# Zero fills, shared weights and batch 0's softplus chain in a one-core Mamba and MoE kernel

**Profile.** How to read it: one execution, slowest core, us unless ns; L and a number is a source line. 1 busy time by engine, 2 the same in 40 slices (tenths; PEclk the granted TensorE clock), 3 DMA queues, 4 the chain that set the end, 5 groups by cost and what they waited for, 6 DMA issues and landing times.

```text
span 871.6 us, 10742 instructions
## 1 busy us (share of the span) xinstructions
PE 721.4 (83%) x3360; PEld 430.4 (49%) x3360; DVE 554.3 (64%) x889; ACT 450.5 (52%) x743; POOL 547.0 (63%) x516
## 2 busy tenths in 40 slices
PE   3369667788689998779987879999799999998684
PEld 2145333444345545335544435444387777786431
DVE  5499899999999978899998999545000000000035
ACT  4879857898547779735667546230122222221113
POOL 3099599796869799587989957223524343442224
PEclk9779989999889999889999999999889999999897
DMA  9822001013011024001014200072349999998494
GB/s 302 282 77 61 26 25 55 31 39 97 25 24 37 2 61 134 26 24 37 13 48 121 60 2 1 0 265 123 79 150 340 329 331 343 326 341 284 88 352 168
DMA packets 45404, 111.79 MB, mean 128 GB/s; under 512 B 12736, under 2 KB 12736, under 8 KB 41264
## 3 DMA queue, kind: packets, MB, share of 16 engines
q1 hardware_dynamic: 38192, 100.74, 33.6%
q0 software_dynamic: 7168, 10.53, 5.4%
HBM read 88.55 MB, written 22.73 MB: 128 GB/s over the span
## 4 chain that ended last, share of the span: by engine, by line
PE 37%; POOL 17%; DVE 16%; DMA 9%; issue 9%; ACT 9%; SPq 0%; POOLq 0%; DVEq 0%; ACTq 0%
PE ps_sum L529 10%; POOL arena L1067 9%; PE ps_misc L434 9%; DVE arena L784 6%; PE ps_ht L409 5%; DMA arena<-x_rows,slots 5%; PE ps_ht L538 5%; PE ps_sum L486 4%; DVE y L794 2%; POOL slot_table L1097 2%; ACT ps_dA L599 2%; POOL xall L1081 2%; POOL rstd L1053 1%; DVE stat L771 1%; DMA b_rows<-xdbl 1%
## 5 line engine op out<-in xcount | busy, mean ns | idle before, releaser
L784 DVE TENSOR_TENSOR_SCAN arena<-ps_dA,arena 128x512 f32<-128x512 f32 x256 | 303.6, 1208 | 19.9 <-ACT ps_dA L599 8.9
L599 ACT ACTIVATE ps_dA<-arena,nA 128x512 f32<-128x512 f32 x256 | 177.5, 694 | 135.6 <-DVE arena L784 135.2
L409 PEld LDWEIGHTS ps_ht<-ident,arena 128*128 128x128 f32 x1024 | 125.0, 148 | 193.7 <-DVE arena L784 99.9
L409 PE MATMUL ps_ht<-ident,arena 128*128 128x128 f32 x1024 | 166.1, 288 | 65.3 <-DVE y L794 46.1
L1067 POOL TENSOR_TENSOR arena<-xnT,arena 128x512 f32<-128x512 f32 x128 | 162.3, 1293 | 31.1 <-DMA arena<-b_rows 21.9
L1067 POOL TENSOR_TENSOR arena<-arena 128x512 f32<-128x512 f32 x128 | 160.4, 1276 | 21.5 <-DVE arena L784 20.9
L486 PE MATMUL ps_sum<-arena,ident 128*128 128x512 f32 x256 | 137.0, 618 | 0.0
L1012 DVE TENSOR_TENSOR arena<-arena,ps_sum 128x192 f32<-128x192 f32 x32 | 11.3, 355 | 194.4 <-ACT arena L713 194.4
L529 PE MATMUL ps_sum<-arena 128*128 128x96 f32 x1024 | 124.4, 282 | 0.0
L529 PEld LDWEIGHTS ps_sum<-arena 128*128 128x128 f32 x1024 | 121.4, 198 | 0.5 <-issue 0.5
L1137 POOL DMA_INDIRECT ffn_rows<-arena,slots x32 | 45.6, 1426 | 110.2 <-ACT arena L720 100.6
(11 more groups left out here) (251 smaller groups left out, 834.8 us busy)
## 6 DMA issues: line engine op xcount, KB each, us to landing
arena<-in_wexp SPq DMA_DIRECT2D x32, 1536.0 KB, 8.9
arena<-b_rows SPq DMA_DIRECT2D x64, 256.0 KB, 3.2
xall<-in_x SPq DMA_DIRECT2D x4, 1024.0 KB, 7.2
ffn_rows<-y SPq DMA_DIRECT2D x1, 4096.0 KB, 19.4
x_rows<-nrm SPq DMA_DIRECT2D x4, 1024.0 KB, 5.0
ffn_rows<-shout SPq DMA_DIRECT2D x16, 256.0 KB, 2.1
arena<-ffn_rows SPq DMA_DIRECT2D x8, 512.0 KB, 12.1
out<-arena SPq DMA_DIRECT2D x8, 512.0 KB, 2.8
```

What stands on the lines that cost most here:

```text
L409: last = nc.tensor.transpose(dst[0:src(j).shape[1], j * width:j * width + k], src(j), ident[0:k, 0:k])
L599: nc.scalar.activation(ps_dA[u % DA_RING], delta[b % 2][:, dt, :], ACT.Exp, scale=nA[:, dt, n:n + 1]).then_inc(dA_ready, 1)
L784: nc.vector.tensor_tensor_scan(h[:, s % 2, dt], ps_dA[u % DA_RING], dbx[:, s % 2, dt, :], 0.0, ALU.mult, ALU.add).then_inc(h_ready, 1)
```

**Old kernel.**

| | before |
|---|---|
| median of 3 runs | 870.41 us (866.95 to 881.95) |
| profiled execution, its time | 873.37 us |
| its span | 871.6 us |
| busy: PE, DVE, POOL, ACT | 721.4, 554.3, 547.0, 450.5 us |
| first scan starts | 46.44 us |
| B store of batch 0, issue to landing, on the chain | 12.25 us |
| ScalarE table loads in Ln bursts | 8, 1283 ns each |
| ffn_rows<-y zero fill | 4096 KB, 19.4 us to landing |

**Task.**

```python
# x: (4, 512, 512); N = 16 states, 64 ranks, 32 experts, 4 chosen per token
xn = layernorm(x)
delta_raw, Bm, Cm = split(xn @ W_xproj.T, [64, 80])
delta = softplus(delta_raw @ W_dt.T + b_dt)
dA  = exp(delta[..., None] * -exp(A_log))
dBx = (delta * xn)[..., None] * Bm[:, :, None, :]
h_t = dA_t * h_(t-1) + dBx_t;  y_t = sum_n h_t * C_t      # scan over l
x1 = x + layernorm(y + xn * D_param)
x2 = layernorm(x1)
out = x1 + layernorm(routed_experts(x2) + (silu(x2 @ sg.T) * (x2 @ su.T)) @ sd.T)
```

**Patch.** The load of x's batch 0 becomes four loads, one for each tile. The zero fills, the fill of the slot table and the loads of the shared weights move behind the first B rows, one group a state in batch 0; the 4 MB fill becomes four of 1 MB. In batch 0, VectorE normalises two of four tiles, copies two of four xnT tiles and does the Relu; Exp follows Abs one tile behind on ScalarE; GpSimd and VectorE share the "+ 1"; GpSimd subtracts the correction from delta rather than VectorE from the log. ScalarE takes the four y tiles in the first scan slots instead of before them. In all batches the four Ln stand in four slots instead of one, with the table set that holds exp and Ln loaded at the start and again ahead of the Ln of batches 2 and 3. GpSimd computes the last batch's 1/sigma later.

```diff
-                uses.append(((name, c, i), at, at + length, max(at + length, at - (4 * n + j) + 4 * m + k), range(8 if free else 2)))
+                emptied_at = 4 * N + i if (name, c) == ("yi", 0) else max(at + length, at - (4 * n + j) + 4 * m + k)
+                banks = [4 + i] if (name, c) == ("yi", 0) else range(8 if free else 2)
+                uses.append(((name, c, i), at, at + length, emptied_at, banks))
...
-        x_loaded = [sem(f"x_loaded{b}") for b in range(B)]
+        x_loaded = [sem(f"x_loaded{b}") for b in range(1, B)]
+        tile_loaded = [sem(f"tile_loaded{t}") for t in range(TT)]
...
-            sp.dma_start(xall[:, 0], xv[0]).then_inc(x_loaded[0], 16)
+            for t in range(TT):
+                sp.dma_start(xall[:, 0, t], xv[0, :, t]).then_inc(tile_loaded[t], 16)
...
-                sp.dma_start(xall[:, b], xv[b]).then_inc(x_loaded[b], 16)
-            sp.dma_start(wsg[:], sgT.rearrange("(t p) i -> p t i", p=P)).then_inc(shared_loaded, 16)
-            sp.dma_start(wsu[:], suT.rearrange("(t p) i -> p t i", p=P)).then_inc(shared_loaded, 16)
-            sp.dma_start(wsd[:], sdT.rearrange("(t p) d -> p t d", p=P)).then_inc(shared_loaded, 16)
-            sp.wait_ge(dve_const, 2)
-            sp.wait_ge(pool_const, 4)
-            sp.dma_start(x2_rows[T:T + CAP, :], y[0:CAP, 1, 0, :]).then_inc(filled, 16)
-            for k in range(2):
-                sp.dma_start(ffn_rows[k][T:T + CAP, :], y[0:CAP, 1, 0, :]).then_inc(filled, 16)
-            sp.dma_start(ffn_rows[1][0:T, :].rearrange("(t p) d -> p t d", p=P),
-                         y[:, 1, 0, :].unsqueeze(1).to_broadcast([P, B * TT, D])).then_inc(filled, 16)
-            sp.dma_start(slot_table.rearrange("(e c) k -> c e k", c=CAP), slots[:]).then_inc(filled, 16)
+                sp.dma_start(xall[:, b], xv[b]).then_inc(x_loaded[b - 1], 16)
+            def fill(n):
+                if n == 0:
+                    sp.wait_ge(dve_const, 2)
+                    sp.wait_ge(pool_const, 4)
+                    sp.dma_start(x2_rows[T:T + CAP, :], y[0:CAP, 1, 0, :]).then_inc(filled, 16)
+                    for k in range(2):
+                        sp.dma_start(ffn_rows[k][T:T + CAP, :], y[0:CAP, 1, 0, :]).then_inc(filled, 16)
+                    sp.dma_start(slot_table.rearrange("(e c) k -> c e k", c=CAP), slots[:]).then_inc(filled, 16)
+                if n < B:
+                    sp.dma_start(ffn_rows[1][n * L:(n + 1) * L, :].rearrange("(t p) d -> p t d", p=P),
+                                 y[:, 1, 0, :].unsqueeze(1).to_broadcast([P, TT, D])).then_inc(filled, 16)
+                elif n < B + 3:
+                    to, of = ((wsg, sgT), (wsu, suT), (wsd, sdT))[n - B]
+                    sp.dma_start(to[:], of.rearrange("(t p) i -> p t i", p=P)).then_inc(shared_loaded, 16)
...
+                if b == 0:
+                    fill(n)
...
+                else:
+                    wait_taken(pe, "yi", 0, u)
+                if o < 2:
+                    wait_taken(pe, "yi", 0, 2 + o)
...
-                    normalise("x", b, j, xall[:, b, j], nrm[:, j, :], xn_ready)
-                if n == 1:
+                    if b > 0 or j < 2:
+                        normalise("x", b, j, xall[:, b, j], nrm[:, j, :], xn_ready)
+                if n == 1 and (b > 0 or j % 2 == 0):
...
-                if n == 5:
+                if n == 5 and b > 0:
-                        act.wait_ge(filled, 80)
+                        act.wait_ge(filled, 128)
-                    nc.scalar.activation(delta[b % 2][:, j, :], ps("draw", b, j), ACT.Relu, bias=bdt[:, j:j + 1]).then_inc(taken("draw", b, j), 1)
-                if n == 7:
-                    act.wait_ge(abs_ready, 4 * b + j + 1)
-                    nc.scalar.activation(soft[:, j], onep[:, j], ACT.Exp, scale=-1.0).then_inc(exp_ready, 1)
-                if n == 8:
+                    if b > 0:
+                        nc.scalar.activation(delta[b % 2][:, j, :], ps("draw", b, j), ACT.Relu, bias=bdt[:, j:j + 1]).then_inc(taken("draw", b, j), 1)
+                for i in ([j] if n == 7 else []) if b > 0 else [j - 1] if n == 4 and j >= 1 else [3] if (n, j) == (5, 0) else []:
+                    act.wait_ge(abs_ready, 4 * b + i + 1)
+                    nc.scalar.activation(soft[:, i], onep[:, i], ACT.Exp, scale=-1.0).then_inc(exp_ready, 1)
+                if n == 8 and b > 0:
-                if n == 9 and j == 0:
-                    for i in range(DT):
-                        act.wait_ge(corr_ready, 4 * b + i + 1)
-                        nc.scalar.activation(soft[:, i], soft[:, i], ACT.Ln, bias=1.0).then_inc(ln_ready, 1)
+                if n == 9:
+                    act.wait_ge(corr_ready, 4 * b + j + 1)
+                    if j == 0 and b > 1:
+                        nc.scalar.preload_act_table_set("natural_log_exp_and_others")
+                    nc.scalar.activation(soft[:, j], soft[:, j], ACT.Ln, bias=1.0).then_inc(ln_ready, 1)
...
+            nc.scalar.preload_act_table_set("natural_log_exp_and_others")
...
+                if (b, n) == (0, 0):
+                    take(("yi", 0, j), y[:, 0, j], ps("yi", 0, j))
...
+                if b == 0 and n == 1 and j == 0:
+                    dve.wait_ge(rstd_ready, NORM["x", 0] + 1)
+                    for i in (2, 3):
+                        nc.vector.tensor_scalar(nrm[:, i, :], xall[:, 0, i], rstd[:, 0, i:i + 1], shift[:, 0, i:i + 1], ALU.mult, ALU.add).then_inc(xn_ready, 1)
+                if b == 0 and n == 2 and j < 2:
+                    nc.vector.tensor_copy(xnT[0][:, 2 * j + 1, :], wait_full(dve, "xnT", 0, 2 * j + 1)).then_inc(taken("xnT", 0, 2 * j + 1), 1)
-                    if j == 0:
-                        dve.wait_ge(x_loaded[n], 16)
+                    if n == 0:
+                        dve.wait_ge(tile_loaded[j], 16)
+                    elif j == 0:
+                        dve.wait_ge(x_loaded[n - 1], 16)
+                if b == 0 and n == 4:
+                    dve.wait_ge(abs_ready, j + 1)
+                    nc.vector.tensor_scalar(delta[0][:, j, :], wait_full(dve, "draw", 0, j), bdt[:, j:j + 1], 0.0, ALU.add, ALU.max).then_inc(taken("draw", 0, j), 1)
+                if b == 0 and n == 8 and j >= 2:
+                    dve.wait_ge(exp_ready, j + 1)
+                    nc.vector.tensor_scalar(onep[:, j], soft[:, j], 1.0, None, ALU.add).then_inc(onep_ready, 1)
...
-                    nc.vector.tensor_tensor(soft[:, j], soft[:, j], onep[:, j], ALU.subtract).then_inc(log1p_ready, 1)
...
-                if b == 0 and n < B and j == 3:
+                if b == 0 and n < 3 and j == 3:
+                if b == 0 and n == 8 and j < 2:
+                    pool.wait_ge(exp_ready, j + 1)
+                    nc.gpsimd.tensor_scalar(onep[:, j, :], soft[:, j], 1.0, None, ALU.add).then_inc(onep_ready, 1)
+                if b == 0 and n == 9:
+                    pool.wait_ge(corr_ready, j + 1)
+                    wait_taken(pool, "draw", 0, j)
+                    nc.gpsimd.tensor_tensor(delta[0][:, j, :], delta[0][:, j, :], onep[:, j], ALU.subtract).then_inc(log1p_ready, 1)
+                if (b, n, j) == (1, 9, 0):
+                    root(3, NORM["x", 3])
...
-                            pool.wait_ge(filled, 80)
+                            pool.wait_ge(filled, 128)
```

**After the run.** Change in run time: -0.96%.

| | before | after |
|---|---|---|
| median of 20 runs each | 874.7 us (866.95 to 885.55) | 865.46 us (860.51 to 876.79) |
| ratio to before, 95% interval | | 0.9904 (0.988 to 0.9928) |
| span of the profiled execution | 871.6 us | 859.6 us |
| first scan starts | 46.44 us | 41.03 us |
| last scan starts | 544.62 us | 538.80 us |

The kernel is faster by about 1% (8.4 us of 874.7 by the ratio); 1.6% was forecast. Of the 12.0 us between the two profiled spans 5.8 had been won when the last scan started (544.62 - 538.80; the scans of the kernel before go on to there, not to about 440 us). The rest lies behind the scans, mostly in the expert loop, whose instructions the change leaves alone. From the first gather of the experts to the end, the traces of before, after and the six experiments have 240.4 to 252.6 us with no order by kernel, so this rest isn't put down to the change.

What follows compares the result with a forecast made beforehand. The prediction took batch 0's front, its B store queued behind the zero fills, to bound the kernel at the start. 870.4 less 8.5 for the front and 5.5 for Ln gave 856.4 us; predicted 856 us, range 847 to 864.

Steps and rivals of the forecast that it cites:

- 8.5 for the front of batch 0: Front of batch 0: first scan 11 us earlier, about 2.5 us lost again in the first slots, net 8.5 us.
- The B store leaves the path: Front of batch 0: with the fills behind, the store takes about 3 us, so B rows lie in SBUF near 29 us.
- The softplus chain hidden under the store, with several us to spare: Batch 0 before the change: last Ln ends at 38.44 us, first dxd at 39.06, while the first scan waits until 46.44.
- The first scan at 35.5 us, half a us behind the first product: Front of batch 0: GpSimd's subtractions end near 34 us, first product at 35, first scan near 35.5, 11 us earlier.
- 2.5 us lost again in the first slots: First scan slots: ScalarE also takes four y tiles, 0.6 us each, between exponentials, losing about 2.5 us.
- Ln, 5.5 us: Batches 1 to 3: one Ln per slot gives back about 2.5 us a batch, less for 2 and 3; 5.5 in all.
- Later B rows beside the fills, nothing lost: Later B rows share the queue with the fills but have three slots of lead; nothing lost was expected.
- The slower outcome of 888 us: Fills and slot-table issue delay B rows some 8 us a slot over four slots, giving 888 us; slower by over 2%: 0.03.

**Why the prediction had the direction right and the gain too large.**

The forecast was 856 us (range 847 to 864), as 870.4 less 8.5 for the front of batch 0 and 5.5 for the Ln of the later batches. Measured were 865.46 us, outside the range, against 874.7 for the kernel before: 8.4 us won by the ratio (0.9904, interval 0.988 to 0.9928) where 14 were forecast. The 870.4 us that the sum starts from, the median of three runs, lay 4.3 us under that of twenty; taken off 870.4 the same gain would have given 862.0 us, inside the range. The gain itself is too small from either base. Both terms had the right sign and were too large.

**The main cause of the measured gain** is two things. The front of batch 0 has its B rows before they are wanted and has a quicker softplus, so the first scan starts at 41.03 us instead of 46.44, of which 4.1 us are left after the first slots. And batch 1's Ln has no table loads: within two scans the lead over the kernel before (how much sooner the same scan starts) grows by 2.82 us. With the Ln part of the change undone the kernel took 872.74 us and gained nothing behind the front; with the zero fills issued first again it took 872.85 us and gained nothing in the front.

**The B store leaves the path: right.** The store of batch 0's B took 12.25 us because it queued behind the zero fills; behind the change it is issued at 19.19 us and the spreads at 20.79 us, and the chain to the first scan has no DMA.

**The softplus chain hidden under the store, with several us to spare: wrong.** The forecast set the end of the first dxd (delta times x, which GpSimd's first product needs) at 39.06 us against the scan at 46.44. But in VectorE's program the first scan stands behind all four dxd, and the last of them ended at 45.22 us, 1.2 us ahead of it. With only the DMAs reordered the kernel took 876.24 us against 876.3, and its first scan started 1.22 us later.

**The first scan at 35.5 us, half a us behind the first product: wrong, by 5.5 us, and this is the step that failed.** The forecast added up GpSimd's work alone, four subtractions of 1.28 us and a product, and let the scan follow the product. For VectorE's eight additions and dxd it had no term. Up to the product it came out nearly right, partly by luck: the first Ln started at 26.37 us, not 28.5, and the four subtractions took 7.33 us from first start to last end (26.42 to 33.75), not 5.1, so they ended near the forecast 34 after all. The first product was over at 36.02 us. Then the first scan waited 5.01 us more for VectorE, whose three remaining pairs of addition and dxd took 6.80 us (34.30 to 41.10).

They were slow because they ran beside GpSimd. Between 25.66 and 41.03 us VectorE was busy 15.16 of 15.37 us, and seven of its operations took 1.49 to 1.64 us instead of 0.42 or 0.69: 1.07 + 2 x 0.94 + 4 x 0.95 = 6.75 us of waiting inside operations, counted as busy. Without it, as an estimate from these lengths, VectorE would have been through near 34.4 us, and the forecast scan would have been within reach. That GpSimd beside them is the cause was shown by a kernel that only makes GpSimd wait longer before its first product: the last three of these operations fell from 1.64 to 0.69 us, the three pairs took 3.98 us, and the stretch to the first scan, with the product now behind all four dxd, fell from 15.37 to 14.07 us. So 1.3 us of the miss were had back by experiment; that the waiting is also behind the rest is the estimate above, argued and not shown, as no kernel ran both engines side by side without it. With the products held and all of the softplus on VectorE the stretch was 14.00 us, no longer than 14.07: the six operations that had been moved to the idle GpSimd had brought this stretch nothing. In the kernel before, GpSimd stood idle for 21.93 us, waiting for B, while all four dxd ran at 0.69 us; those lengths did not hold once the wait was gone.

**2.5 us lost again in the first slots: right in kind, 1.3 us in size** (lead 5.41 us at the first scan, 4.10 at scan 36), where ScalarE takes the y tiles between exponentials. The kernel with only the DMAs reordered, which takes them before the scans, lost nothing there (-1.22 and -1.11 us). No run moved the y tiles alone.

**Ln, 5.5 us: mis-sized.** The forecast had 2.5 us at each of three batches, less where loads remain. Batch 1 gave 2.82 us. At batches 2 and 3 the lead rises by 1.4 us at the Ln and falls by 1.0 to 1.1 when the scans reach Tanh, which leaves 0.0 to 0.3 us a batch. Timeline of the kernel after at the first Tanh behind batch 2's Ln:

```profile
235.91 1.28 ACT L698 ACT_TABLE_LOAD   x1
...
237.20 0.60 ACT L698 ACTIVATE hs<-ps_misc 128x512 f32<-128x512 f32 x1
```

With the set for exp and Ln in place Tanh needs a load of its own, so a load that stood at the Ln burst (the four Ln in one slot) stands here instead. The forecast named this load but took 2.5 us a batch for the spreading of the four Ln. That part is nothing: with the Ln back in one slot and the loads as in the kernel after, batch 1 gave 2.81 us all the same, at 867.31 us. What was won is the loads saved, two at batch 1 and none in number at batches 2 and 3. Over the whole scan stage the Ln part is worth 3.3 to 3.9 us in four traces, and 1.7 in that of the kernel after.

**Later B rows beside the fills, nothing lost: right.** The slot-table fill, issued in 10.77 us before, takes 0.52 us at its new place. From 42.5 us on a spread and a 1 MB fill are issued together once a state (42.48 and 42.85 us, then 47.38 and 47.75), and up to the last scan no product of GpSimd waits for a B row in that trace. The slower outcome of 888 us did not come.

**What stays open.** The lead of the kernel after drops by 1.53 us at scan 84, is back at 6.98 us by scan 112 (while three other kernels with the Ln part, whose lead did not drop, gained 0.3 us), and drops by 1.4 us for good late in batch 3. In the first, TensorE's clock is at half (granted clock 0.50, 1.2 GHz) for 3.4 us; busy time by stretch:

```profile
175.00:178.40 3.40, 3.40 (x8) 1.61 (x8) 3.37 (x10) 2.90 (x5) 3.40 (x3) 0.50 0.23 83
```

Its chain of waits runs through TensorE there (two matmuls 1.71 us), where the trace of before has GpSimd. The kernel with the Ln back in one slot and the sets named has the clock at half there too (granted clock 0.51 from 175.30 to 178.40 us) and the same drop (6.72 to 5.19 us). In the five other kernels the clock was full (1.00 from 175 to 179 us) and the lead did not drop. So clock and drop go together, but no run sets where the clock falls, and that the drops are its doing is argued, not shown. How much of the 8.4 us falls behind the scans is open too: the expert stage differs by up to 12 us between traces of unchanged instructions.

**What to carry to other kernels.**

Before moving elementwise work from VectorE to an idle GpSimd, check whether both read SBUF at that time: if so, add the lengths instead of overlapping them, as the lengths here did (0.69 us alone, 1.64 beside GpSimd), and look for VectorE operations that take more than twice their usual length though the engine shows as busy. When a DMA ends a wait, ask what ends just under it: a queue reordered alone brought nothing here, since VectorE's work ended only 1.2 us sooner. And look at what stands ahead of an operation in its own engine's program, not only at what hands it its data: the first scan had its data at 36 us and started at 41. A table set that holds both functions pays where it saves the load, and only moves it where a third function follows.

**What was not expected of the hardware.**

- A one-input "+ 1" of VectorE (128x512, f32, SBUF to SBUF) waited too: 1.49 us beside a GpSimd subtraction, 0.41 us where GpSimd was at rest when it began. GpSimd's operations grew as well, from 1.23 to 1.65 us beside VectorE's.
- The scans were not slowed: 1.22 us each beside the products, with one of their inputs in PSUM. So the pairing that rules the front doesn't show in the stage that follows it.
- In one execution TensorE's granted clock first fell from full to half (2.4 to 1.2 GHz) at 22.1 us, in the middle of a burst of matmuls, and in the five others with the new front at 28.2 to 30.6 us, behind the burst. VectorE's first operation of the softplus chain came 3.3 us later by it (28.96 us against 25.66), 0.33 of which had been lost before the fall.
- The fill of the slot table (20 KB) held the queue for 10.77 us when it was issued behind 4 MB of fills, and for 0.52 us ahead of them.
